# A graph network on one Trainium2 core: four side jobs of the kernel put beside other stages

## The chip, the cores and the metric

The kernel runs on one core of one Trainium2 chip. The core has five engines that run their own instruction streams and meet at semaphores: TensorE (PE; its weight loads are listed as PEld), VectorE (DVE), ScalarE (ACT), GpSimd (POOL) and SyncE (SP). The metric is the device time of one execution, in microseconds (us); lower is better.

## The reference, cut to what matters

There are N = 3125 nodes with D = 256 features and 53125 edges sorted by destination. Two layers are added to the node features `x`.

Layer 0 adds a graph network `gnn`, a hyperbolic mix `mix` and a mixture of eight experts:

```python
x0 = x * gate(x, query); h = concat(x0, query, x * query)
h = relu(rgat(h, W1)); h = h + relu(rgat(h, W2)); h = relu(rgat(h, W3))   # rgat: below
gnn = normalize(h @ proj_w + proj_b + x0)
ft = o @ w_res * factor_of_norm(o) + b_res        # last step of the mix: a row times one factor, plus a bias
mix = ft * min(tanh(|ft|), 1 - 1e-5) / |ft|
x = x + gnn + mix;  x = x + experts(layernorm(x))
# rgat: xw = h @ W[r];  alpha = segment_softmax(leaky(xw[type, dst] @ Q + xw[type, src] @ K), dst)
#       out[n] = sum over edges into n of alpha * xw[type, src] + b
```

Layer 1 adds a weighted sum of `support[dst]` over the edges grouped by source node, an attention mix, and a feed-forward block on only half of the nodes:

```python
weights = layernorm(x) @ wr + br                  # one number per node
sel = top_k(weights, int(0.5 * N))[: k - 1]       # ranks of 3125 numbers
y[sel] = (gelu(xl[sel] @ w1 + b1) @ w2 + b2) * weights[sel];  x = x + xl + y
```

## The kernel before, in words

Nodes are cut into 25 tiles of 125 (`NT` = 25, `TP` = 125), edges into 416 chunks of 128 (`CH` = 416). The program is a row of stages (`stage`, L141), each of which ends with a barrier over all engines, so a stage starts only when the slowest engine or transfer of the one before is through. A stage in which POOL issued transfers also ends with a reset of POOL's queue. The stages that matter here, in order:

- `rs_` (`row_starts`, L389): for each node the position of its first edge. DVE first finds the tile number `hi` of each edge's destination by 13 comparisons of 128x800 and 13 sums (L415, L416), then writes one-hot blocks of the tile number (`one_hi`, L419, all 13 parts first) and of the place in the tile (`one_lo`, L425, 13 parts of 128x4000 in two buffers). PE multiplies each part by 32 small products (L446) and two more give prefix sums (L450, L451).
- `g1w_` (`load_projection`, L1667): the first projection's weights are loaded and 48 small products (L1696, 96 records) fold the attention vectors into them. An object is run `beside` this: its PE part comes before these products in PE's order, its DVE part ahead of the last copy on DVE. Here it is `Buckets` (L459), which sorts the edges by source tile: a beginning (L480 to L495), 25 counts (L499), offsets from two PE products (L502 to L505, L543, L544), then 25 times four steps on 128x416 in a software pipeline: mark (L510), running count (L517), own (L524), place (L531). Its results are `rec` (4 numbers for each edge) and `rec_at` (where each record goes). A second block of the stage follows from 285 us.
- `g1t_`: the first projection. For each of 25 tiles: DVE normalises (`norm`, L1799), PE turns it, the gate is computed (PE, ACT, DVE), PE multiplies (L1885, 8 products of 512 columns, and L1893, 4 of 16 columns), DVE adds constants and SP stores. PE's order per visit is turn(t), half of the rows of t-1, gate of t, the other half, keys. Beside it, POOL scatters the first 200 of the 416 chunks of edge records (`RecordScatter`, L559, `EARLY_RECS`).
- `m0a_`, `m0b_` (`mix0`): the mix. In both POOL gathers keys (L660); in `m0b_` a loop over the tiles runs on PE, ACT and DVE, and after it a tail: the floor and root of the norms (L1576, L1512), 25 biases (L1584, DVE), 25 squares (L1518, ACT), root and tanh (L1520, L1522), 25 scalings (L1594, DVE) and 25 stores of `fx` by SP (L1465).
- `s1_`, `s2_`, `s3_` (`edge_softmax`, L673): softmax over the edges, mostly a chain on DVE from the load of `q_rows` (L712) to the last copy (L821). Then `a1_`, `a2_`, `a3_` (`edge_layer`): 416 gathers by POOL (L998), a mask by DVE (L1012), PE and ACT; `a3_` ends with `OutputTail`, which loads `fx` and adds it to `x` in five pieces (L1190) between 25 adds (L1192).
- `mor_` and the experts: POOL scatters the other 216 records (40 in `mor_`, 22 with each of eight experts), ahead of each expert's store (L2427).
- `a4_` (`source_sums`), `l5_` (statistics), `dw_` (`depth_weights`, L3012): 25 norms and weighted sums on DVE, one at a time (L3041, L3043), the weights stored to memory and read back to every partition (`w_rows`), 74 comparisons that count ranks (L3057, L3059, L3061). `f2_` (`feed_forward`, L2880): weights loaded by SP (L2904 to L2906), then for each tile turn (L2982), first product (L2993, 16 of them), gelu (L2971), second product (L3002, 8 of them), and on DVE three steps (L2947, L2949, L2953) that need the ranks through `coef`; SP stores.

## Time and profile before

| | us |
|---|---|
| median of three runs | 5451.91 (5448.27 to 5456.3) |
| the profiled execution | 5467.52 |
| its span | 5465.7 |
| busy: PE, DVE, ACT, POOL | 3486.9 (64%), 2719.3 (50%), 1461.6 (27%), 2976.9 (54%) |

The profile lists, for one execution, the instructions of each engine with start and duration. In a view in order of time a row is: start, duration, engine, line, operation, output<-inputs, shape, count, and in brackets the idle time before it and what ended it. In a view by groups a row is: line, engine, operation, names, shape, count | busy us, mean ns | idle time before, releaser. In a view by stretches a row is: start:end, length, then busy us of PE, PEld, DVE, ACT and POOL, each with its count of instructions, the granted clock of PE (1.00 is the higher of two levels, 2.4 GHz; 0.50 is 1.2 GHz), the busy share of the DMA engines, and GB/s. A float32 product of PE is listed as two records. "SPq" and "POOLq" are the sequencers of those engines, and "PEq L147" or "POOLq L147" as a releaser is the end of the stage before.

### The profile page before, as it was taken

To read this page: it belongs to the slowest core of one execution; us is meant where nothing else is said; L and a number is where in the kernel's file an instruction comes from. 1 tells how busy PE (TensorE), PEld (TensorE's weight loads), DVE (VectorE), ACT (ScalarE), POOL (GpSimd) and SP (SyncE) were. 2 spreads that over 40 slices of the span, in tenths; PEclk is the share of its full clock that TensorE was granted. 3 is DMA by queue.
4 is the path that set the end of the run, shared out by engine and by line. 5 is a ranking of instruction groups with operands and counts; after the bars stand their busy time and mean duration, and the time that the engine had idled before them with its cause. 6 is when DMAs were issued, how large, how long until landed. Compare 5 with 4: busy or idle time off the path is not lost. (4 is left out here: it accounts for less than half of the span.)

```text
span 5465.7 us, 72808 instructions
## 1 busy us (share of the span) xinstructions
PE 3486.9 (64%) x19586; PEld 2849.4 (52%) x19586; DVE 2719.3 (50%) x6407; ACT 1461.6 (27%) x3112; POOL 2976.9 (54%) x3068
## 2 busy tenths in 40 slices
PE   0589546632888879058886834444397479998139
PEld 0455535522777745057776833334254257776038
DVE  5932257748666446476663553334001535655552
ACT  0011232320444401034442012222011126664013
POOL 0067667731777677257775737773665117777000
PEclk9999779965999889579996655555699699999569
DMA  2122100011777544157774332221232113333100
GB/s 56 47 60 68 17 2 2 2 44 58 211 211 211 139 123 102 24 156 211 211 211 90 105 91 54 53 53 57 63 94 64 54 38 105 105 104 104 28 22 18
DMA packets 299521, 473.78 MB, mean 87 GB/s; under 512 B 131352, under 2 KB 180075, under 8 KB 298519
## 3 DMA queue, kind: packets, MB, share of 16 engines
q0 software_dynamic: 151008, 319.22, 22.0%
q1 hardware_dynamic: 132038, 131.51, 8.4%
q10 hardware_dynamic: 16130, 19.20, 1.1%
q8 instruction: 126, 2.06, 0.2%
q14 instruction: 219, 1.79, 0.1%
HBM read 406.16 MB, written 64.65 MB: 86 GB/s over the span
## 5 line engine op out<-in xcount | busy, mean ns | idle before, releaser
L998 POOL DMA_INDIRECT a_x<-table,row_src x1248 | 1182.1, 947 | 772.7 <-POOLq L147 393.1
L1047 PE MATMUL a_sums<-a_mask,a_x 128*128 128x128 f32 x7488 | 1083.5, 301 | 507.6 <-issue 349.9
L1047 PEld LDWEIGHTS a_sums<-a_mask,a_x 128*128 128x128 f32 x7488 | 975.5, 209 | 615.9 <-issue 376.5
L660 POOL DMA_INDIRECT gn_ex<-k_tab,row_src x800 | 777.3, 972 | 284.9 <-issue 245.5
L1012 DVE SCALAR_TENSOR_TENSOR a_mask<-a_iota,rel,gn_ex 128x512 f32<-128x512 f32 (+1 forms) x1248 | 708.6, 610 | 0.8 <-issue 0.5
L1060 ACT COPY gn_h_t<-a_sums 128x508 f32 x832 | 486.7, 585 | 584.8 <-PE a_sums L1047 584.6
L906 POOL DMA_INDIRECT a_x<-support,la_s_row x464 | 446.0, 961 | 166.8 <-issue 139.6
L559 POOL DMA_INDIRECT s_rec<-re_rec,re_rec_at x200 | 196.9, 984 | 363.1 <-POOLq L147 300.8
L1023 DVE TENSOR_TENSOR gn_h_t<-gn_h_t,a_sums 128x4 f32 x832 | 133.9, 161 | 358.3 <-ACT gn_h_t L1060 346.8
L958 PE MATMUL a_sums<-a_x,a_mask 128*125 128x256 f32 x928 | 265.6, 413 | 60.3 <-DMA a_x<-support,la_s_row 46.7
L2097 PE MATMUL p_rows<-w_w,gn_h_t 128*125 128x512 f32 (+1 forms) x800 | 263.4, 498 | 42.4 <-PEq L147 42.4
L559 POOL DMA_INDIRECT s_rec<-mo_late_rec,mo_late_at x216 | 211.5, 979 | 142.0 <-DMA mo_late_at<-late_at 66.2
L1023 DVE TENSOR_TENSOR w_h<-w_h,a_sums 128x1 f32 x416 | 64.8, 156 | 348.4 <-ACT w_h L1060 346.7
L958 PEld LDWEIGHTS a_sums<-a_x,a_mask 128*125 128x125 f32 x928 | 170.8, 200 | 117.4 <-DVE a_mask L917 52.6
L1060 ACT COPY w_h<-a_sums 128x127 f32 x416 | 110.6, 266 | 418.2 <-PE a_sums L1047 416.2
L2097 PEld LDWEIGHTS p_rows<-w_w,gn_h_t 128*125 128x125 f32 x800 | 155.1, 246 | 129.1 <-issue 129.1
L927 DVE TENSOR_TENSOR l_agg<-l_agg,a_sums 125x256 f32 x232 | 97.2, 419 | 207.3 <-PE a_sums L958 204.7
L2041 PE MATMUL p_kl_ps<-w_k,p_kl_hot 125*128 125x50 f32 (+1 forms) x896 | 157.3, 333 | 52.6 <-DVE p_kl_hot L2008 52.5
L2041 PEld LDWEIGHTS p_kl_ps<-w_k,p_kl_hot 125*128 125x128 f32 x896 | 149.5, 226 | 70.6 <-DVE p_kl_hot L2008 58.9
L2008 DVE TENSOR_SCALAR p_kl_hot<-p_kl_lo,part_col 125x512 f32<-125x512 f32 x112 | 55.6, 496 | 227.3 <-DMA p_kl_lo<-lo_rows 227.2
L2019 DVE SCALAR_TENSOR_TENSOR p_kl_own<-iota_row,hi_c,p_kl_ps 128x50 f32<-128x50 f32 (+1 forms) x448 | 116.0, 321 | 99.9 <-PE p_kl_ps L2041 99.7
L2081 ACT COPY p_out<-p_rows 125x1024 f32<-125x1024 f32 (+1 forms) x50 | 34.6, 692 | 460.3 <-PE p_rows L2097 460.3
(589 smaller groups left out, 6081.4 us busy)
## 6 DMA issues: line engine op xcount, KB each, us to landing
p_kl_lo<-lo_rows SPq DMA_DIRECT2D x112, 250.0 KB
a_x<-table,row_src POOLq DMA_INDIRECT x1248, 3.7
moe_w<-in_L_ffn_w SPq DMA_DIRECT2D x16, 1024.0 KB
gn_ex<-k_tab,row_src POOLq DMA_INDIRECT x800, 2.5
table<-g1t_rows SPq DMA_DIRECT2D x50, 250.0 KB
table<-p_out ACTq DMA_DIRECT2D x50, 250.0 KB
a_x<-support,la_s_row POOLq DMA_INDIRECT x464, 2.8
h_old<-gn_h_t SPq DMA_DIRECT2D x1, 6250.0 KB, 20.7
```

The costliest lines, as they stand in the source:

```text
L559: pool.indirect_dma_start(self.S.s_rec, bass.IndirectOffsetOnAxis(ap=self.rec_at[:, c:c + 1], axis=0), self.rec[:, c, :], None, bounds_che ...
L660: pool.indirect_dma_start(S.k_edge[:, c, 0:self.H], None, self.k_tab, bass.IndirectOffsetOnAxis(ap=S.row_src[:, c:c + 1], axis=0)).then_in ...
L906: pool.indirect_dma_start(x[s][:, u, :], None, table, bass.IndirectOffsetOnAxis(ap=S.s_row[:, c:c + 1], axis=0)).then_inc(landed[s], 16)
L958: last = pe.matmul(sums[:, v % SUMS, 0:width], mask[v % MASKS][:, u, :], x[s][:, u, :], start=(u == 0), stop=(u == PAIR - 1))
L998: pool.indirect_dma_start(x[v % BODY][:, u, :], None, table, bass.IndirectOffsetOnAxis(ap=S.row_src[:, c:c + 1], axis=0)).then_inc(landed[ ...
L1012: last = dve.scalar_tensor_tensor(mask[v % MASKS][:, u], iota[:, 0:P].unsqueeze(1).broadcast_to([P, H, P]), S.rel[:, c:c + 1], S.ex[:, c, ...
L1023: dve.tensor_tensor(at, at, sums[:, c % SUMS, 0:H * P].rearrange("p (h n) -> p h n", h=H)[:, :, 0:1], ALU.add).then_inc(added, 1)
L1047: last = pe.matmul(sums[:, c % SUMS, h * P:(h + 1) * P], x[v % BODY][:, u, h * HID:(h + 1) * HID], mask[v % MASKS][:, u, h, :], start=True ...
L1060: nc.scalar.copy(out[:, :, bass.ds(first + 1, P - 1)], sums[:, c % SUMS, 0:H * P].rearrange("p (h n) -> p h n", h=H)[:, :, 1:P]).then_inc( ...
L2019: last = dve.scalar_tensor_tensor(self.own[g % 2][:, u], block, S.hi_c[:, c:c + 1], at, ALU.is_equal, ALU.mult)
L2041: last = pe.matmul(self.ps[g % 2][:, u // 2, u % 2, 0:self.BLOCKS * self.H], self.hot[g % 2][:, u * P:(u + 1) * P], self.k[:].rearrange("p ...
L2097: last = pe.matmul(ps[s][:, r, 0:width], S.h_t[:, c, t * TP:(t + 1) * TP], w[:, c, r, :], start=(c == 0), stop=(c == CHUNKS - 1))
```

## The change

- `row_starts` becomes the class `RowStarts` and runs `beside` `load_projection` in `g1w_`, in the place of `Buckets`. The stage `rs_` is gone. `hi` comes from a product, two conversions and two corrections, 11 instructions in all with the beginning, in place of 26. `one_hi` is made part by part with `one_lo`.
- `Buckets` runs inside the tile loop of `g1t_`, which is now unrolled: beginning with visit 0, five counts with each of visits 1 to 5, the two PE products with visit 6, offsets with 7, three of the 25 quadruple steps with each of visits 8 to 17. SP stores all of `rec` and `rec_at` to memory before the store of the last tile.
- No scatter runs in `g1t_`. 88 run in each of `s1_` and `s2_`, from records that SP loads ahead of `q_rows`; 240 (not 216) remain for the experts' stages: 40 and 25 with each expert.
- The tail of the mix leaves `m0b_`, where `fx` is stored tile by tile as the projection gives it. The root, the biases, squares, factors and the addition to `x` run as single steps inside the chunk loop of `a3_` (`OutputTail.vector_step`, `scalar_step`).
- `dw_` and `f2_` become one stage `df_`. All 25 norms are kept, sums and norms alternate on DVE, 25 additions run while the weights travel out and back, then the ranks. PE and ACT run the whole feed-forward from the first norm on, ACT copies each result out, and after the ranks DVE adds `b2` and multiplies by `coef` tile by tile. The weights are loaded by SP at the start of `a4_`.

```diff
-EARLY_RECS = 200
+EARLY_RECS = 176
...
+    def vector_part(self, dve, n):
+        S = self.S
+        if n == 0:
+            self.st = Steps(dve, self.step)
+            st = self.st
+            st(dve.memset(self.ones_t[:], 1.0))
+            st(dve.tensor_scalar(self.before[:], S.iota_row[0:TP, 0:TP], S.part_col[0:TP, 0:1], None, ALU.is_gt))
+            st(dve.tensor_scalar(self.fix[:], S.dst_c[:], 1.0 / TP, None, ALU.mult))
+            st(dve.tensor_copy(self.near[:], self.fix[:]))
+            st(dve.tensor_copy(self.hi[:], self.near[:]))
+            st(dve.scalar_tensor_tensor(self.lo[:], self.hi[:], float(-TP), S.dst_c[:], ALU.mult, ALU.add))
+            st(dve.tensor_scalar(self.fix[:], self.lo[:], 0.0, None, ALU.is_lt))
+            st(dve.tensor_tensor(self.hi[:], self.hi[:], self.fix[:], ALU.subtract))
+            st(dve.tensor_scalar(self.fix[:], self.lo[:], float(TP), None, ALU.is_ge))
+            st(dve.tensor_tensor(self.hi[:], self.hi[:], self.fix[:], ALU.add))
+            st(dve.scalar_tensor_tensor(self.lo[:], self.hi[:], float(-TP), S.dst_c[:], ALU.mult, ALU.add))
+        if self.FIRST <= n < self.LAST:
+            b, BL = n - self.FIRST, self.BL
+            c = slice(b * BL, (b + 1) * BL)
+            if b >= 2:
+                dve.wait_ge(self.counted, b - 1)
+            dve.tensor_tensor(self.one_hi[b % 2][:], self.hi[:, c].unsqueeze(2).broadcast_to([P, BL, NT]),
+                              S.iota_row[:, 0:NT].unsqueeze(1).broadcast_to([P, BL, NT]), ALU.is_equal).then_inc(self.made, 1)
+            dve.tensor_tensor(self.one_lo[b % 2][:], self.lo[:, c].unsqueeze(2).broadcast_to([P, BL, TP]),
+                              S.iota_row[:, 0:TP].unsqueeze(1).broadcast_to([P, BL, TP]), ALU.is_equal).then_inc(self.made, 1)
...
+    def tensor_part(self, pe, n):
+        if self.FIRST < n <= self.LAST:
+            b = n - self.FIRST - 1
+            pe.wait_ge(self.made, 2 * b + 2)
+            for c in range(self.BL):
+                last = pe.matmul(self.ps[:, 0:NT], self.one_lo[b % 2][:, c, :], self.one_hi[b % 2][:, c, :],
+                                 start=(b == 0 and c == 0), stop=(b == self.PARTS - 1 and c == self.BL - 1))
+            last.then_inc(self.counted, 1)
...
+    def vector(self, dve, n):
+        if n == 0:
+            self.st = Steps(dve, self.step)
+            self.begin(dve, self.st)
+        for t in range(5 * (n - 1), 5 * n):
+            if 0 <= t < NT:
+                self.count_tile(dve, t)
+        if n == 7:
+            self.offsets(dve, self.st)
+        for step in range(3 * (n - 8), 3 * (n - 7)):
+            for behind, phase in ((3, self.place), (2, self.take), (1, self.count_up), (0, self.mark)):
+                if n >= 8 and 0 <= step - behind < NT:
+                    phase(dve, step - behind)
+        if n == 18:
+            dve.wait_ge(self.placed, NT)
+            dve.tensor_copy(self.S.rec_at[:], self.at[:]).then_inc(self.ready, 1)
...
+            def _(pool):
+                if records is not None:
+                    pool.wait_ge(rec_in, 32)
+                    scatter(pool, range(at.stop - at.start))
+                    scatter.finish(pool)
...
+                    sp.dma_start(rec[:], S.all_rec[:, at, :]).then_inc(rec_in, 16)
+                    sp.dma_start(rec_at[:], S.all_at[:, at]).then_inc(rec_in, 16)
...
+            @block.sync
+            def _(sp):
+                last_stage.load(sp)
...
+    BIAS, FACTOR, ADD = 24, 80, 96
...
+        if self.BIAS <= v < self.BIAS + 2 * NT and (v - self.BIAS) % 2 == 0:
+            t = (v - self.BIAS) // 2
+            if t == 0:
+                dve.wait_ge(self.fx_in, 32)
+            dve.scalar_tensor_tensor(self.fx[:, t, :], self.fx[:, t, :], f3[:, t:t + 1], self.mb[:], ALU.mult,
+                                     ALU.add).then_inc(self.biased, 1)
+        if v == self.FACTOR:
+            dve.wait_ge(self.squares, NT)
+            dve.tensor_scalar(ss4[:], ss4[:], MIN_NORM * MIN_NORM, None, ALU.max).then_inc(self.floor4, 1)
+        if v == self.FACTOR + 8:
+            dve.wait_ge(self.root4, 2)
+            after(dve, dve.reciprocal(ss4[:], ss4[:]), self.step, 3)
+            after(dve, dve.scalar_tensor_tensor(f4[:], f4[:], MAXNORM, ss4[:], ALU.min, ALU.mult), self.step, 4)
+        if self.ADD <= v < self.ADD + 2 * NT and (v - self.ADD) % 2 == 0:
+            t = (v - self.ADD) // 2
+            dve.scalar_tensor_tensor(self.S.x[:, t, :], self.fx[:, t, :], f4[:, t:t + 1], self.S.x[:, t, :], ALU.mult, ALU.add)
...
-            if t % PART == 0:
-                at = slice(t, t + PART)
-                dve.tensor_tensor(self.S.x[:, at], self.S.x[:, at], self.fx[:, at], ALU.add)
...
-                    st = Steps(dve, f4_step)
-                    dve.wait_ge(n3_copied, NT)
-                    dve.tensor_scalar(ss3[:], ss3[:], MIN_NORM * MIN_NORM, None, ALU.max).then_inc(f3_in, 1)
-                    dve.wait_ge(f3_root, 1)
-                    st(dve.reciprocal(ss3[:], f3[:]))
-                    st(dve.scalar_tensor_tensor(f3[:], f3[:], ATANH_MAX, ss3[:], ALU.min, ALU.mult))
-                    dve.wait_ge(proj_copied, NT)
-                    with dve.Fori(0, NG) as i:
-                        for u in range(GROUP):
-                            t = i * GROUP + u
-                            dve.scalar_tensor_tensor(tile(S.fx, t), tile(S.fx, t), col(f3, t), bres[:], ALU.mult,
...
-            scatter = RecordScatter(S, b, S.rec, S.rec_at)
...
-                    scatter(pool, range(EARLY_RECS))
-                    scatter.finish(pool)
...
+                    unrolled((0, norm), (2, halves), (1, gate_it), (2, keys), (0, lambda i, u: buckets.vector(dve, u)), lag=3)
...
+                    def records(i, u):
+                        if u == NT - 1:
+                            sp.wait_ge(buckets.ready, 1)
+                            sp.dma_start(S.all_rec, S.rec[:]).then_inc(late_kept, 16)
+                            sp.dma_start(S.all_at, S.rec_at[:]).then_inc(late_kept, 16)
...
+                edge_softmax(nc, S, f"s{layer}_", S.q_at, HEADS, ahead,
+                             records=((layer - 1) * EARLY_RECS // 2, layer * EARLY_RECS // 2))
...
+                sp.wait_ge(weighed, 1)
                 sp.dma_start(w_dram.rearrange("(t p) -> p t", p=TP), w[:],
                              allow_slow_non_contiguous=True).then_inc(spread_in, 16)
                 sp.wait_ge(spread_in, 16)
                 sp.dma_start(w_rows[:], spread(w_dram, TP)).then_inc(spread_in, 16)
+                for t in range(NT):
+                    sp.wait_ge(made, t + 1)
+                    sp.dma_start(out[t * TP:(t + 1) * TP, :], result[:, t, :]).then_inc(stored, 16)
...
+                for t in range(NT + 1):
+                    if t < NT:
+                        dve.tensor_scalar(xa[:, t, :], S.x[:, t, :], S.ln_r[:, t:t + 1], S.ln_b[:, t:t + 1], ALU.mult,
+                                          ALU.add).then_inc(normed, 1)
+                    if t:
+                        dve.wait_ge(normed, t)
+                        if t > 1:
+                            dve.wait_ge(scored, t - 1)
+                        dve.tensor_tensor_reduce(junk[:], xa[:, t - 1, :], L.wr[:], 1.0, 0.0, ALU.mult, ALU.add,
+                                                 score[:, t - 1:t]).then_inc(scored, 1)
+                dve.wait_ge(scored, NT)
+                dve.tensor_scalar(w[:], score[:], L.br[:, 0:1], None, ALU.add).then_inc(weighed, 1)
...
+                for t in range(NT):
+                    dve.tensor_tensor(S.x[:, t, :], S.x[:, t, :], xa[:, t, :], ALU.add).then_inc(based, 1)
+                dve.wait_ge(weighed, 1)
                 dve.wait_ge(spread_in, 32)
...
+                st(dve.tensor_tensor(coef[:], rank[:, 0], w[:], ALU.mult))
+                dve.wait_ge(based, NT)
+                for t in range(NT + 1):
+                    if t < NT:
+                        dve.wait_ge(f_kept, t + 1)
+                        dve.tensor_tensor(result[:, t, :], result[:, t, :], L.b2[:], ALU.add).then_inc(biased, 1)
+                    if t:
+                        dve.wait_ge(biased, t)
+                        dve.scalar_tensor_tensor(result[:, t - 1, :], result[:, t - 1, :], coef[:, t - 1:t], S.x[:, t - 1, :],
+                                                 ALU.mult, ALU.add).then_inc(made, 1)
...
+                turn(0)
+                for t in range(NT + 1):
+                    if t < NT:
+                        hide(t)
+                    if t + 1 < NT:
+                        turn(t + 1)
+                    if t:
+                        project(t - 1)
```

## Rows read from the trace of the kernel before

**Rows 1.** Stretches: us, busy PE, PEld, DVE, ACT, POOL, granted clock, DMA share.

```profile
311.00:400.00 89.00, 89.00 (x390) 53.75 (x389) 21.43 (x55) 14.51 (x45) 67.89 (x69) 1.00 0.28 67
744.00:1160.00 416.00, 279.56 (x1650) 243.40 (x1650) 291.67 (x425) 119.89 (x274) 316.27 (x320) 0.87 0.07 2
1216.00:1340.00 124.00, 26.42 (x136) 23.40 (x135) 96.16 (x91) 8.39 (x6) 0.00 (x0) 0.50 0.17 48
3230.00:3755.00 525.00, 247.15 (x832) 192.31 (x832) 175.98 (x834) 110.64 (x416) 393.39 (x416) 0.50 0.26 66
5101.00:5264.00 163.00, 0.00 (x0) 0.00 (x0) 124.43 (x235) 0.00 (x0) 0.00 (x0) 0.50 0.05 11
5290.00:5460.00 170.00, 167.69 (x1146) 155.69 (x1146) 39.13 (x92) 69.63 (x215) 0.00 (x0) 1.00 0.06 18
```

**Rows 2.** Groups by line, stage `rs_`: busy us, mean ns, idle before.

```profile
L425 DVE TENSOR_TENSOR rs_one_lo<-rs_lo,iota_row 128x4000 bf16<-128x4000 f32 x13 | 55.1, 4317 | 0.0
L446 PE MATMUL rs_deg_ps<-rs_one_hi,rs_one_lo 128*125 128x25 bf16 x416 | 46.6, 263 | 67.1 <-DVE rs_one_lo L425 67.1
L419 DVE TENSOR_TENSOR rs_one_hi<-rs_hi,iota_row 128x800 bf16<-128x800 f32 x13 | 11.8, 985 | 0.0
```

**Rows 3.** Order of time on DVE, `rs_` and `g1w_` (between: 100 bucket steps).

```profile
102.67 0.11 DVE L408 MEMSET rs_zero_b<- 128x64 uint32 x1 [0.84 <-PEq L147]
...
227.28 0.38 DVE L510 TENSOR_SCALAR g1w_bu_hot<-g1w_bu_tile_no 128x416 f32<-128x416 f32 x1
...
283.69 0.59 DVE L531 TENSOR_TENSOR g1w_bu_at<-g1w_bu_at,g1w_bu_own 128x416 f32<-128x416 f32 x1
...
284.61 0.25 DVE L1705 COPY g1w_wqk<-g1w_wqk_ps 128x96 f32<-128x96 f32 x1
```

**Rows 4.** Groups by line, `g1w_` and `g1t_`: small products on PE.

```profile
L1696 PE MATMUL g1w_wqk_ps<-g1w_qk,g1w_w_t 128*128 128x8 f32 x96 | 20.6, 361 | 0.0
L1893 PE MATMUL g1t_qk_ps<-g_wqk,g1t_x 128*125 128x16 f32 x100 | 14.7, 260 | 0.0
```

**Rows 5.** Order of time, end of `g1t_` and first of `m0a_`.

```profile
548.79 0.33 SPq L1912 DMA_DIRECT2D k_tab<-g1t_k_rows  x1
...
560.13 0.97 POOL L559 DMA_INDIRECT s_rec<-re_rec,re_rec_at  x1 [0.30 <-issue]
572.87 0.42 SPq L1297 DMA_DIRECT2D m0a_wconv<-in_conv_w  x1
```

**Rows 6.** Order of time, end of `m0b_` and first of `s1_`.

```profile
1156.58 0.94 POOL L660 DMA_INDIRECT gn_ex<-k_tab,row_src  x1 [0.30 <-issue]
...
1182.84 22.47 SPq L1465 DMA_DIRECT2D fx_rows<-kg_fx  x25
1215.78 0.32 SPq L712 DMA_DIRECT2D s_q_rows<-q_at  x1
```

**Rows 7.** Order of time on POOL: first gathers after the ends of `m0a_`, `a1_`.

```profile
743.75 0.94 POOL L660 DMA_INDIRECT gn_ex<-k_tab,row_src  x1 [12.30 <-POOLq L147]
...
1930.75 0.99 POOL L660 DMA_INDIRECT gn_ex<-k_tab,row_src  x1 [7.71 <-POOLq L147]
```

**Rows 8.** Order of time, last step of `s1_` and first gather of `a1_`.

```profile
1336.31 3.07 DVE L821 COPY gn_ex<-s_rows_ps 128x1664 f32<-128x1664 f32 x1 [5.07 <-PE s_rows_ps L864]
1342.40 0.94 POOL L998 DMA_INDIRECT a_x<-table,row_src  x1 [184.88 <-POOLq L147]
```

**Rows 9.** Groups by line, the end of `a3_` on DVE.

```profile
L1190 DVE TENSOR_TENSOR x<-x,a_ot_fx 125x1280 f32<-125x1280 f32 x5 | 7.4, 1484 | 0.0
```

**Rows 10.** Groups by line on POOL, eight experts.

```profile
L2427 POOL DMA_DIRECT2D expert_out<-moe_out x8 | 6.4, 806 | 62.1 <-DVE moe_out L2418 62.1
```

**Rows 11.** Order of time, `dw_` and `f2_`.

```profile
5159.12 3.47 DVE L3059 TENSOR_SCALAR_CACHE_REDUCE dw_big<-dw_w_rows,dw_weight 125x3125 f32<-125x3125 f32 x1 [22.95 <-DMA dw_w_rows<-depth_weights]
...
5274.68 0.65 PE L2982 MATMUL f_turn<-ident,f_xa 125*128 125x125 f32 x2 [197.11 <-DVE f_xa L2928]
...
5461.21 0.48 DVE L2953 SCALAR_TENSOR_TENSOR f_res<-f_f_ps,coef,f_res 125x256 f32<-125x256 f32 x1 [4.69 <-PE f_f_ps L3002]
```

More of the change, by code:

```diff
@@ L533, in vector @@
[L533 to L544 removed]
+        st(dve.scalar_tensor_tensor(self.off[:], self.ps[:, 0:NT], -1.0, self.off[:], ALU.add, ALU.add))
@@ L547, with tensor @@
+    def tensor(self, pe, n):
+        if n == 6:
+            pe.wait_ge(self.counted, NT)
+            pe.matmul(self.ps[:, 0:NT], self.before[:], self.count[:], start=True, stop=True)
+            pe.matmul(self.ps[:, NT:2 * NT], self.S.ones[:], self.count[:], start=True, stop=True).then_inc(self.summed, 1)
 class RecordScatter:
@@ L1408, in _ @@
                 def _(pe):
[L1409 removed]
+                    pe.wait_ge(weights_in, 144)
                     def turn(i, u):
```

541 lines of the change are left out of this document (236 added, 305 removed).

## The prediction, made before the changed kernel was run

> **What bounds the kernel now.** Every stage ends in a barrier, so the span is a sum of stages, and in each the question is which engine is last. I read the view by stretches first, then the groups by line inside a stage, then the order of time at its ends. Five stages matter. (1) `rs_` is a chain on DVE with PE waiting behind it: the one-hot blocks take 55.1 and 11.8 us, PE's 416 products 46.6 us between them [rows 2]. (2) `g1w_` is DVE again, until 284.86 [rows 3]. PE's 96 records there take 20.6 us and are hidden [rows 4]. (3) `g1t_` is PE: 89.0 of 89.0 us busy at granted clock 1.00, with DVE at 21.4 [rows 1]. Its end, though, belongs to POOL's scatters: SP issues its last store at 548.79, the last scatter goes out at 560.13, and the next stage begins at 572.87 [rows 5]. (4) The tail of `m0b_` follows the last gather at 1156.58, and its stores run until 1205.31 [rows 6]. (5) `dw_` leaves PE at 0.00 for 163 us, and the stage after it has PE at 167.7 of 170 [rows 1]. These two run one after the other and needn't. In the softmaxes POOL is idle for 124 us, DVE busy for 96 [rows 1]. In `a3_` POOL sets the pace with 416 gathers in 525 us, 1.26 us each, DVE at 176 [rows 1].
>
> **Part by part, against the profiled execution (5467.52 us).** It stands 15.6 us, 0.29%, above the median of 5451.91. The saving is taken off both.
>
> A. *Rows' starts into `g1w_`.* Before, from 102.67 to 284.86 [rows 3]. After: the eleven opening instructions, nine of them on 128x416. The cheapest and dearest of that size in the rows are 0.38 and 0.59 us [rows 3], so the nine take 3.4 to 5.3, and with the two small ones I put the opening at 5.0 us. Then 13 parts of 0.91 + 4.24 us (11.8/13, 55.1/13 [rows 2]) = 67.0. PE's 32 products of a part take 46.6/13 = 3.6 us and run beside the next part; only the last 3.6 are exposed. The copy of the counts and two pairs of prefix products: 1.4 (estimate, four records of about 0.25 plus two semaphores). In PE's order the 96 weight-folding records come behind all this, and the cover they had is gone: 20.6 us in the open [rows 4]. Last copy 0.25. Together 97.9 against 182.2: **-84.3**. Bounds: if the 96 records ran at the pace of the tile loop's 16-column ones, 14.7/100 = 0.147 instead of 0.215 each [rows 4], -91; with 3 us more for the opening, -81. I take 0.215, since it is the row of this instruction. The loads of the weights were landed before PE's first of these and have more time now.
>
> B. *Buckets into the tile loop, scatters out.* A tile is 42 records on PE, of which 390 fill 89.0 us: 9.6 a tile, and I use 9.7 [rows 1]. DVE has 21.4 us in 89, so 2.3 a tile. The heaviest visits (8 to 17) add three bucket steps: (284.28 - 227.28)/25 = 2.28 us each [rows 3], 6.8 together. 9.2 fits under 9.7, with little room. The counts (five of 0.5) fit easily. The opening, about 7 us on DVE, stands ahead of the second tile's norm, which PE wants before that is through: +2 (0 to +7). The whole record store (0.85 MB) is issued ahead of the last tile's stores, at a DMA share of 0.28 [rows 1]: 0 to +2. The end: last store at 548.79, +2 for the opening, +2.5 to land (estimate), +4.2 for three stage exits. For that last number: the last `fx` store goes out by 1205.31 and `s1_` starts at 1215.78, 10.5 us, the store's backlog and landing included [rows 6], so 4.2 is at the low side and 8 a bound. So about 557.5 against 572.87 [rows 5]: **-15** (-18 to 0).
>
> C. *The mix's tail out of `m0b_`.* The end is then set by the last gather, issued by 1157.52 [rows 6]. After the last gather of `m0a_` the next one came 12.30 us later, in the next stage [rows 7]; SP starts 0.6 earlier than POOL. So `s1_` starts at about 1169.2 instead of 1215.78: **-46.5** (-42 to -48). The stores of `fx` now go out under the loop, SP having nothing else.
>
> D. *88 scatters in each of two softmaxes.* The pitch of scatters is 0.97 + 0.30 = 1.27 us [rows 5], or 416/320 = 1.30 beside a DVE that is 70% busy [rows 1]; 88 take 112 to 115 us. They start when the records are there, about 4 us into the stage, and end at 116 to 119, before DVE's last step, which ends 123.6 us in (1339.38 - 1215.78) [rows 6, 8]. POOL's last transfers then need 7.7 us to the next stage (`a1_` [rows 7]) against 3.0 from DVE's end to the first gather now [rows 8]. So 124 to 127 on one side, 126.6 on the other: nearly level. SP's two loads ahead of `q_rows` delay DVE's chain by about 1.5, and the reset of the queue adds some 0.5. I take **+4** for both, from 0 to +14 (12.30 instead of 7.7 after the last scatter).
>
> E. *Tail steps into `a3_`.* 25 biases, 25 squares and 25 additions of about 0.5 us on DVE or ACT, at most one of each in two pairs of chunks, beside gathers of 1.26 us each; DVE has 349 us of 525 free [rows 1]. They cost nothing as long as DVE keeps ahead; if it fell behind, up to +5. The five additions of 1.48 us go [rows 9]; four of them lie in the way of the tile adds: **-3.4**.
>
> F. *Three more scatters per expert.* 3.8 us, where POOL waits 62.1/8 = 7.8 us for the expert's result (the first of these waits longer) [rows 10]: 0, up to +3. The loads of the last feed-forward ahead of `a4_`'s gathers: 0, up to +3.
>
> G. *One last stage.* It starts where `dw_` did, near 5101.7 [rows 1]. PE needs the first norm only, 0.5 us, then the same 186.5 us that it took from 5274.68 to 5461.21 [rows 11]: until 5288.8. Then ACT's copy, DVE's addition and multiplication, three times some 0.45 with gaps: 5290.3. The last store took 4.0 us from DVE's end (5461.69) to the end of the span (5465.7): 5294.3. **-171.4**. The cover: DVE's own chain is 25 norms and sums, some 22 us, the weights' round trip, 23 us (22.95 of it was idle [rows 11], and now hides the base additions), ranks from 5159.12 to the stage's end near 5264 [rows 1, 11], 105 us, so 5252; then 20 waiting tiles at about 0.95 make 5271, 17 us before PE is through. If that cover went, the end would be DVE's. Bounds -163 to -174.
>
> Sum: -84.3 - 15 - 46.5 + 4 - 3.4 - 171.4 = **-316.6**. The profiled execution would take 5150.9; the median 5135.3.
>
> **A rule against it.** Beside a DVE 70% busy, mostly with two-input work, a gather of `m0b_` took 316.3/320 = 0.99 us, against 393.4/416 = 0.95 in `a3_` [rows 1]: 4% for POOL. The Trainium skill ("GPSIMD Engine Reference", section 1, Specifications) says that POOL's SBUF interfaces are shared with VectorE and that they contend when a DVE instruction has two SBUF inputs; as a full lock this would stop the scatters under the softmax's chain. By the row that is 4% and is in D's bounds; the rival below prices the full lock.
>
> **The rivals.** *R1: the exposed products run faster.* After `rs_`'s products PE is warm and they take 0.147 each: 6.5 us less, 5129. For it: the tile loop's row; against: that row is of back-to-back full-width work, and in `g1w_` the slow pace held for all 20.6 us [rows 4]. *R2: DVE becomes the bound in `g1t_`.* 0.5 us of margin a tile, and the steps stand in one queue with the gate's and the keys' steps, for which PE waits. If each of the ten heavy visits loses 1 to 2 us: +10 to +20, 5145 to 5155. If nothing hides (6.8 x 10 + 2.5 x 5 = 80 us): 5215. That would also be the case of a change that only moves the buckets and saves nothing by it. *R3: the end is DVE's.* If the ranks or the round trip take 17 us more than now, each further us counts; or the softmax's end is POOL's at 12.30: +10, 5145. *R4: POOL is locked out while DVE works.* Then 88 scatters take 113 + 96 us: +80 for each softmax, 5295. *R5, slower than before: the same lock reaches the gathers of `a3_`,* whose DVE gets more work in every visit. Its price must exceed 317 us over 176 scatters and 416 gathers, 0.53 us each: from a pitch of 1.80 on instead of 1.27, the kernel is slower. No row of POOL shows more than 1.30.
>
> **How the numbers follow.** Forecast as summed: 0.60. R1: 0.10. R2: 0.16 small, 0.03 in full. R3: 0.05. R4: 0.03. R5: 0.02. No change at all (moves of this size cancelling): 0.01. The likeliest gives 5135; the forecast's own bounds, -335 to -285 with few of them together, are 5117 to 5167. With R1 and the small R2, 5115 to 5168 holds about 8 in 10. Within 0.2% of before is about what a measurement of this kernel can tell from no change; faster by more 0.97, within it 0.01, slower 0.02.
>
> **What would show it.** A: `g1w_`'s first block lasts 98 us, with DVE's one-hot parts at 5.15 and PE's 96 records at the end, DVE idle for about 22 us before its last copy. B: `g1t_` tiles at 9.7 us in the middle; at 11 R2 is right. C: 12 us between the last gather of `m0b_` and `s1_`. D: DVE still ends the softmax. G: PE busy for 186 us in a row from the stage's start, DVE idle behind PE at its end. Wrong it would be if POOL's pitch beside DVE rose above 1.4, or if PE in the last stage waited for DVE or ACT.

## The result, and the profile after

The changed kernel took 5215.37 us (median of four, 5208.42 to 5221.59), the one before in the same comparison 5450.09 (5447.16 to 5456.3). The ratio is 0.9568 [0.9551, 0.9584]: 234.7 us less. The forecast was 5135 with a range up to 5168, so the result lies 47 us outside it. The profiled execution took 5217.36 with a span of 5215.6, 250.1 below the span before.

Every stage ends in a barrier, so the two traces can be laid side by side by the time at which the first instruction of each stage starts (one engine's, or a transfer command of SP):

| stage | before | after | difference | forecast |
|---|---|---|---|---|
| `rs_` and `g1w_` | 198.5 | 112.8 | -85.6 | A -84.3 |
| `g1t_` | 271.7 | 260.6 | -11.1 | B -15 |
| `m0a_` | 170.3 | 169.9 | -0.4 | 0 |
| `m0b_` | 472.6 | 426.7 | -45.9 | C -46.5 |
| `s1_`, `s2_` | 125.9, 125.6 | 158.9, 160.6 | +68.0 | D +4 |
| `a1_` to `a2_` with the projections | 1709.2 | 1704.1 | -5.1 | 0 |
| `s3_` | 53.1 | 53.5 | +0.4 | 0 |
| `a3_` | 557.2 | 558.5 | +1.3 | E -3.4 |
| experts' stages, to `la_` | 513.1 | 514.1 | +1.0 | F 0 |
| `la_` to `l5_` | 801.9 | 800.6 | -1.3 | 0 |
| `dw_` and `f2_` | 364.0 | 192.4 | -171.6 | G -171.4 |

Almost the whole miss is one row, D. The stretches, in the columns of [rows 1] and in the same order of stages (the softmax cut in two where DVE's chain ends):

```profile
311.00:400.00 89.00, 89.00 (x393) 54.03 (x392) 67.44 (x140) 14.74 (x46) 0.00 (x0) 1.00 0.24 69
647.00:1063.00 416.00, 287.58 (x1650) 251.28 (x1650) 291.89 (x425) 119.96 (x275) 314.81 (x320) 0.84 0.08 10
1073.00:1198.00 125.00, 26.58 (x136) 23.58 (x136) 96.44 (x91) 9.63 (x7) 100.44 (x71) 0.51 0.19 51
1198.00:1232.00 34.00, 0.00 (x0) 0.00 (x0) 0.12 (x1) 0.00 (x0) 17.04 (x18) 0.50 0.02 2
5024.00:5208.00 184.00, 183.09 (x1247) 171.32 (x1246) 144.57 (x300) 70.92 (x250) 0.00 (x0) 0.98 0.09 25
```

In `g1t_` DVE went from 21.4 to 67.4 us in 89 and PE still never stops: the buckets are hidden. In the last stage PE is busy for 183 of 184 us with DVE at 144.6 beside it. In the softmax DVE does what it did before (96.4 against 96.2 us busy), but POOL got only 71 scatters out beside it and 18 more follow, with every other engine idle. One of the 18 is counted in both stretches.

The block that now ends with the folding products, in order of time; it answers to [rows 3, 4]:

```profile
179.64 20.63 PE L1763 MATMUL g1w_wqk_ps<-g1w_qk,g1w_w_t 128*128 128x8 f32 x96
200.31 0.26 DVE L1772 COPY g1w_wqk<-g1w_wqk_ps 128x96 f32<-128x96 f32 x1 [18.86 <-PE g1w_wqk_ps L1763]
```

The end of the softmax and the start of the next stage, in order of time; it answers to [rows 8]:

```profile
1194.83 3.07 DVE L869 COPY gn_ex<-s_rows_ps 128x1664 f32<-128x1664 f32 x1 [5.07 <-PE s_rows_ps L912]
...
1219.23 0.98 POOL L593 DMA_INDIRECT s_rec<-s_rec,s_rec_at  x1 [0.30 <-issue]
...
1231.88 0.29 DVE L1078 COPY a_iota<-iota_row 128x128 f32<-128x128 f32 x1 [33.99 <-PEq L155]
```

DVE's last step ends at 1197.90, 125.0 us into the stage (123.6 before). The last scatter ends at 1220.21, and DVE idles 33.99 us for the barrier. The scatters of this stage as a group by line:

```profile
L593 POOL DMA_INDIRECT s_rec<-s_rec,s_rec_at x88 | 117.5, 1335 | 43.7 <-issue 26.5 <-DMA s_rec_at<-all_at 17.2
```

and those of the experts' stages:

```profile
L593 POOL DMA_INDIRECT s_rec<-mo_late_rec,mo_late_at x200 | 196.6, 983 | 71.3 <-issue 60.6 <-POOLq L155 10.7
```

The same instruction takes 1335 ns here and 983 there. 58 of the 88 are below 1.05 us, 9 above 2. The stage's own loads are not what slows them: while these run and DVE waits for `q_rows`, a scatter takes 0.98, in order of time on POOL and DVE:

```profile
1083.98 0.98 POOL L593 DMA_INDIRECT s_rec<-s_rec,s_rec_at  x1 [0.30 <-issue]
...
1086.84 3.46 DVE L773 TENSOR_TENSOR_SCAN s_q_all<-inside,s_q_rows 104x512 f32<-104x512 f32 x3 [12.55 <-DMA s_q_rows<-q_at]
```

What stands beside the long ones, in order of time:

```profile
1105.37 4.42 DVE L789 TENSOR_TENSOR s_q_all<-s_q_all,s_q_rows 104x4096 f32<-104x4096 f32 x1
1105.90 4.75 POOL L593 DMA_INDIRECT s_rec<-s_rec,s_rec_at  x1 [0.30 <-issue]
...
1117.15 2.29 DVE L799 TENSOR_TENSOR s_rowed<-s_rows_ps,s_q_all 104x2048 f32<-104x2048 f32 x1
1118.28 0.98 POOL L593 DMA_INDIRECT s_rec<-s_rec,s_rec_at  x1 [0.30 <-issue]
...
1119.48 2.29 DVE L800 SCALAR_TENSOR_TENSOR s_rowed<-s_rowed 104x2048 f32<-104x2048 f32 x1
1119.56 3.06 POOL L593 DMA_INDIRECT s_rec<-s_rec,s_rec_at  x1 [0.30 <-issue]
```

While DVE adds two SBUF tiles of 104x4096 for 4.42 us, one scatter is out for 4.75 and ends 0.86 us after DVE. At 1119.48 the same happens with 3.06. Between them an addition of 2.29 us that takes one input from PSUM lets a scatter pass in 0.98. Sorted by the DVE step beside them, 15 scatters beside steps of 2.29 or 4.42 us lose 19.8 us together, 12 beside the running maxima and sums (`TENSOR_TENSOR_SCAN`, mostly 1.2 us, two inputs) lose 9.7, and all others 1.5.

The end of the last stage, in order of time; it answers to [rows 11]:

```profile
5208.90 0.37 ACT L3069 COPY l_agg<-df_f_ps 125x256 f32<-125x256 f32 x1 [3.08 <-PE df_f_ps L3108]
...
5209.64 0.88 DVE L3046 SCALAR_TENSOR_TENSOR l_agg<-l_agg,df_coef,x 125x256 f32<-125x256 f32 x2
```

### The profile page after: what moved, and what is told of

Same layout as the page of the kernel before. It is cut to its first block and busy times, and to the rows that moved or that the text cites. A ratio compares the mean times of both kernels' runs of the same rounds, so it can differ in the third digit from the quotient of the medians.

```text
span 5215.6 us, 71651 instructions
## 1 busy us (share of the span) xinstructions
PE 3494.7 (67%) x19586; PEld 2858.9 (55%) x19586; DVE 2674.5 (51%) x6352; ACT 1453.0 (28%) x3128; POOL 3038.8 (58%) x3068
## 5 line engine op out<-in xcount | busy, mean ns | idle before, releaser
L593 POOL DMA_INDIRECT s_rec<-mo_late_rec,mo_late_at x240 | 236.8, 987 | 147.2 <-issue 72.2
L689 POOL DMA_INDIRECT q_at<-gn_q_node,gn_start_row x25 | 30.0, 1200 | 483.5 <-issue 483.5
L593 POOL DMA_INDIRECT s_rec<-s_rec,s_rec_at x176 | 235.0, 1335 | 81.2 <-issue 53.0
```

The costliest lines, as they stand in the source:

```text
L593: pool.indirect_dma_start(self.S.s_rec, bass.IndirectOffsetOnAxis(ap=self.rec_at[:, c:c + 1], axis=0), self.rec[:, c, :], None, bounds_che ...
```

## The experiments

The kernel before was timed again beside each group of runs: 5450.09 us beside the changed kernel, 5458.01 beside experiments 1, 2, 3 and 5, 5456.56 beside 4, 6, 7 and 8. So a difference between medians of two groups can be some 8 us off, and the stages of the traces are the firmer reading.

**1. The kernel before, traced a second time.** No edit.

> The kernel before, unchanged, for a second trace of it. The profiled execution of before stood 17.4 us above its median, that of the changed kernel 2.0 above its own, so the two traces differ by 250.1 us and the medians by 234.7. If the difference was that execution's: this trace is nearer to 5450, and one stage that moves data (m0b_, the gathers of a1_ to a3_, or moe) is shorter by some 15 us in it. If it is the profiling: it stands at 5465 again, with every stage as in the first trace.

The stretch of `m0b_` in it, in the columns of [rows 1]:

```profile
741.00:1148.00 407.00, 266.93 (x1650) 231.39 (x1650) 292.16 (x427) 120.09 (x276) 311.00 (x316) 0.90 0.07 2
```

It took 5448.45 us. Of the 19 us by which its span is shorter, 9.8 lie in `m0b_`, which took 462.8 instead of 472.6 (the expectation of experiment 7 has both 0.5 lower): PE needs 266.9 us for the same 1650 records at granted clock 0.90, against 279.56 at 0.87 [rows 1], and its last product ends 406.9 us into the stage, not 416.7. The trace of experiment 8, where `m0b_` is as before, has 469.4 with PE's end at 413.6. In all three the stage ends 55.8 to 55.9 us after PE's last product. So the length of `m0b_` before hangs on PE, and on a clock that differs from one execution to the next. After the change it doesn't: the six traces of kernels with the whole change have 426.7 to 427.8 us, with PE at 270.2 to 291.5 busy, and each ends 13.9 to 14.2 us after the last gather.

**2. Four kinds of DVE step beside scatters.**

> The changed kernel with extra DVE work in s1_ and s2_, after DVE's last step and beside POOL's last 25 or so scatters: three additions with both inputs in SBUF (104x2048), three scalings with one SBUF input (104x4096), three additions with one input in PSUM and one in SBUF (104x2048), three copies from SBUF (104x2048). The extra work changes no value that is used. Theory L (lock by kind: POOL can't issue an indirect transfer while a DVE instruction with two SBUF inputs runs, and gets on when that instruction ends): the three or four scatters beside the first additions take 1.5 to 2.7 us, those beside the other nine instructions stay at 0.98 us. Rival B (any busy DVE slows POOL): scatters beside all four kinds are longer. Rival M (the scatters were slowed by the weights' load in the first 30 us of the stage and by memory traffic): none beside the extra work is longer than 1.1 us. Time: L +3 to +8 us over the changed kernel, M 0, B +10 to +20.

```diff
                 dve.tensor_copy(S.ex[:, :, 0:H].rearrange("p (k c) h -> p h k c", k=KB), rows_ps[:, :, :, 0:CK])
+                if records is not None:
+                    for _ in range(3):
+                        st(dve.tensor_tensor(bwd[:], fwd[:], bwd[:], ALU.add))
+                    for _ in range(3):
+                        st(dve.tensor_scalar(q_all[:], q_all[:], 0.5, None, ALU.mult))
+                    for _ in range(3):
+                        st(dve.tensor_tensor(bwd[:], rows_ps[0:CK], fwd[:], ALU.add))
+                    for _ in range(3):
+                        st(dve.tensor_copy(bwd[:], fwd[:]))
```

5235.02 us in one run, 19.7 above the changed kernel's median; `s1_` and `s2_` take 169.0 and 171.0, 10.1 and 10.4 more. That is more than the +3 to +8 of L and lies in the range that B had. The added steps stand where POOL works off its last scatters; in order of time on both engines (DVE's three of a kind are one row):

```profile
1199.15 6.92 DVE L872 TENSOR_TENSOR s_q_all<-s_q_all 104x2048 f32<-104x2048 f32 x3
1200.05 2.22 POOL L593 DMA_INDIRECT s_rec<-s_rec,s_rec_at  x1 [0.30 <-issue]
1202.58 2.03 POOL L593 DMA_INDIRECT s_rec<-s_rec,s_rec_at  x1 [0.30 <-issue]
1204.91 3.61 POOL L593 DMA_INDIRECT s_rec<-s_rec,s_rec_at  x1 [0.30 <-issue]
1206.11 6.95 DVE L874 TENSOR_SCALAR s_q_all<-s_q_all 104x4096 f32<-104x4096 f32 x3
1208.83 4.35 POOL L593 DMA_INDIRECT s_rec<-s_rec,s_rec_at  x1 [0.30 <-issue]
1213.09 6.94 DVE L876 TENSOR_TENSOR s_q_all<-s_rows_ps,s_q_all 104x2048 f32<-104x2048 f32 x3
1213.48 0.98 POOL L593 DMA_INDIRECT s_rec<-s_rec,s_rec_at  x1 [0.30 <-issue]
...
1218.62 0.98 POOL L593 DMA_INDIRECT s_rec<-s_rec,s_rec_at  x1 [0.30 <-issue]
1219.91 1.52 POOL L593 DMA_INDIRECT s_rec<-s_rec,s_rec_at  x1 [0.30 <-issue]
1220.07 3.75 DVE L878 COPY s_q_all<-s_q_all 104x2048 f32<-104x2048 f32 x3
1221.73 2.20 POOL L593 DMA_INDIRECT s_rec<-s_rec,s_rec_at  x1 [0.30 <-issue]
```

Additions with two SBUF inputs (2.29 us each, 0.03 us apart): one scatter begins in each; the first two end 0.85 and 0.86 us after the end of their addition. Scalings with one input: the third scatter, begun at 1204.91 in the last addition, ends 0.12 us after the first scaling, the next one begins in the second, is not let through between second and third, and ends 0.12 us after the last. The three scalings of 104x4096 take 2.29 us each, as long as the additions of half the size, so DVE moves one input at double pace here. Additions with an input from PSUM: five scatters in a row at 0.98, nothing lost. Copies in SBUF (1.23 us each): 1.52 and 2.20, again past the gap between the second and the third, and each ending 0.12 or 0.13 us after a copy. `s2_` repeats each of these durations within 0.02 us. Neither B nor M gives such a pattern, for five scatters run free beside the third kind and the longest stand beside two others. L is right that the kind decides, but it named only two-input steps and forecast 0.98 beside the other nine; the one-input steps from SBUF to SBUF hold POOL at least as well, and this is why the run took longer than L had.

**3. Fewer scatters in each softmax.** 56 of the 176 go out at the end of `g1t_`, once the buckets are ready; 60 remain for each softmax.

> The changed kernel, but 56 of the 176 early scatters run in g1t_ as soon as the buckets are ready (visit 18, 391 us), and 60 in each of s1_ and s2_ instead of 88. Theory L: 66 scatters were through 118 us into s1_, so 60 end before DVE's chain does, POOL's drain of 7 to 8 us lies beside it, and each softmax stage takes 127 to 129 us instead of 158.9 and 160.6. In g1t_ DVE's steps are short (0.69 us at most), 56 scatters take 72 to 75 us and end near 465, so m0a_ starts within 2 us of 476.3. Total -62 us (-58 to -66) against the changed kernel, 5153. Rival M (memory traffic in the first 30 us slows them, whatever their number): the first 25 scatters keep their delay; softmax 130 to 140, total -40 to -60. Rival E (the long end of the softmax stages is the exit after POOL's transfers, not the scatters): the stages stay over 150.

```diff
+FIRST_RECS = 56
...
+                @block.gpsimd
+                def _(pool):
+                    pool.wait_ge(buckets.ready, 1)
+                    scatter(pool, range(FIRST_RECS))
+                    scatter.finish(pool)
...
-                             records=((layer - 1) * EARLY_RECS // 2, layer * EARLY_RECS // 2))
+                             records=(FIRST_RECS + (layer - 1) * (EARLY_RECS - FIRST_RECS) // 2,
+                                      FIRST_RECS + layer * (EARLY_RECS - FIRST_RECS) // 2))
```

5159.99 us (5151.76 to 5163.09), ratio 0.9455 [0.9437, 0.9472]: 55.4 below the changed kernel's median, and 63.3 below it when each is taken against the kernel before of its own group (298.0 less against 234.7 less). The forecast was 58 to 66. `s1_` and `s2_` take 127.4 and 127.3 us, 64.7 less together, and `g1t_` 2.7 more. The spans of the two traces differ by 56.4, since `a2_`, which the edit doesn't touch, took 605.6 against 597.7 in the changed kernel's trace (604.3 to 606.4 in the four other traces of kernels with the whole change). The groups by line on POOL, softmaxes and `g1t_`:

```profile
L594 POOL DMA_INDIRECT s_rec<-s_rec,s_rec_at x120 | 174.6, 1455 | 63.9 <-issue 36.0 <-DMA s_rec_at<-all_at 28.0
L594 POOL DMA_INDIRECT s_rec<-re_rec,re_rec_at x56 | 55.0, 981 | 409.1 <-DVE re_rec_at L515 392.3 <-issue 16.7
```

and the end of `s1_` in order of time on DVE:

```profile
1197.78 3.07 DVE L870 COPY gn_ex<-s_rows_ps 128x1664 f32<-128x1664 f32 x1 [5.07 <-PE s_rows_ps L913]
1203.57 0.29 DVE L1079 COPY a_iota<-iota_row 128x128 f32<-128x128 f32 x1 [2.72 <-PEq L156]
```

The lock is still there (1455 ns each), but POOL is through first: DVE idles 2.72 us before `a1_`, as in the kernel before (2.39). What cost 68.0 us was POOL's lateness and not a slower DVE. Rival E is out, and so is M, whose softmax was to stay at 130 to 140.

**4. Two-input steps cut by head.** The same sums, each in pieces of 104x512.

> The changed kernel with DVE's wide two-input steps in the softmaxes (fourteen of 104x2048 at 2.29 us, one of 104x4096 at 4.42 us) cut into pieces of 104x512, back to back, with the same result. Theory L (a scatter can't be issued during such an instruction and gets in at its end, between two of them): no scatter of s1_ takes longer than 2.0 us (now up to 4.75), those beside the cut steps 1.5 us; POOL is through about 4 us earlier, though DVE's chain is about 3 us longer: s1_ takes 153 to 157 us instead of 158.9. Rival C (POOL stays out while DVE's instructions follow each other without a gap, whatever their length): the long scatters stay at 2 to 4.75 us and the stage at 158 to 162.

```diff
+                def by_head(out, in0, in1, op):
+                    for h in range(out.shape[1]):
+                        last = dve.tensor_tensor(out[:, h], in0[:, h], in1[:, h], op)
+                    return last
...
-                st(dve.tensor_tensor(q_all[:], q_all[:], qr, ALU.add))
+                st(by_head(q_all[:], q_all[:], qr, ALU.add))
```

with thirteen more steps cut in the same way. 5202.32 us in one run, 13.1 below the changed kernel's median; `s1_` took 144.4 and `s2_` 145.8, 14.5 and 14.8 less. (`a2_`, not touched, took 8.4 more than in the changed kernel's trace.) In order of time, the addition of 104x4096 of before in eight pieces:

```profile
1109.02 4.91 DVE L770 TENSOR_TENSOR s_q_all<-s_q_all,s_q_rows 104x512 f32<-104x512 f32 x8
1109.55 1.02 POOL L593 DMA_INDIRECT s_rec<-s_rec,s_rec_at  x1 [0.30 <-issue]
1110.87 1.50 POOL L593 DMA_INDIRECT s_rec<-s_rec,s_rec_at  x1 [0.30 <-issue]
```

Beside the pieces a scatter takes 1.02 to 1.50, none in the stage more than 1.94, and the mean falls from 1335 to 1169 ns. DVE pays 3.4 us for it. POOL does get in between two pieces, so C falls for steps with two inputs (for the one-input steps of experiment 2 it held), and the gain of 14.5 us a softmax is more than L had put down (153 to 157 us for `s1_`). What is left of the lock, 16.4 us, stands mostly beside the steps that were not cut: 11.0 beside the `TENSOR_TENSOR_SCAN` steps. The work of DVE is the same; how long each step holds POOL decides.

**5. Folding products between the parts.**

> The changed kernel, but in g1w_ PE folds the attention vectors in twelve portions of four products between the parts of RowStarts, where it waits 1.55 us a part for DVE, instead of behind all of them. If the 20.6 us in the open were the lost cover and nothing else: a part becomes 3.6 + 1.72 = 5.3 us on PE against 5.15 on DVE, so the first block ends 18 us earlier (182 to 184 instead of 200.8), total -18 us (-15 to -20), 5197. If the products run slower in between the bf16 ones, or PE's mixing of the two kinds costs more than their sum: -5 to -12.

```diff
-            if beside is not None:
-                beside.tensor(pe)
-            pe.wait_ge(loaded, 96)
...
+                for n in range(beside.LAST + 5):
+                    if n == 3:
+                        pe.wait_ge(loaded, 96)
+                    if 3 <= n < 3 + len(pairs):
+                        fold(*pairs[n - 3])
+                    beside.tensor_part(pe, n)
```

The stage takes 100.1 us instead of 112.8. The median is 5210.31 (5206.67 to 5211.99), ratio 0.955 [0.9534, 0.9566]: 5 below the changed kernel's median, and 13.0 when each is taken against the kernel before of its own group. The two intervals overlap, so the gain is shown by the stage and not by the medians. In order of time on PE:

```profile
121.84 1.88 PE L1761 MATMUL g1w_wqk_ps<-g1w_qk,g1w_w_t 128*128 128x8 f32 x8 [5.53 <-DMA g1w_w<-in_W]
123.57 3.57 PE L471 MATMUL g1w_st_ps<-g1w_st_one_hi,g1w_st_one_lo 128*125 128x25 bf16 x32
126.98 1.85 PE L1761 MATMUL g1w_wqk_ps<-g1w_qk,g1w_w_t 128*128 128x8 f32 x8
```

The products fit in the 5.12 us of a part, so mixing the two kinds cost nothing. The first block became 13.5 us shorter, where 18 were forecast. The first row shows why: the weights landed only at 121.8, PE waited 5.53 us for them, and DVE then 4.23 for PE. Behind all parts, as in the changed kernel, the products never met this landing. From the first of eight records to the next product it is 1.73 us here, 0.216 each: they run no faster, though PE works without a gap.

**6. Both mends together.** Experiments 3 and 5 in one kernel.

> The changed kernel with both edits that gained: 56 scatters in g1t_ and 60 in each softmax, and the folding products between the parts of RowStarts. The two lie in different stages, so they should add: g1w_ 13 us shorter, the softmaxes 64 us, g1t_ 3 us longer. 5145 to 5155, that is -5 to -13 against the spread alone.

5147.19 us (5140.7 to 5149.92), ratio 0.943 [0.9417, 0.9442]. This is the best kernel of the case, 68.2 below the changed one, and 12.8 below the spread alone by the medians (309.4 below the kernel before of its group, against 298.0: 11.4). `g1w_` took 100.0, `g1t_` 263.6, `s1_` 127.5, `s2_` 127.3: the two mends add up.

**7. The mix's tail alone.** The kernel before with only the tail moved into `a3_`.

> The kernel before with one part of the change alone: the mix's tail taken out of m0b_ and put into a3_'s chunk loop. The first profile of before gave m0b_ 472.1 us, the second 462.3, since the tile loop in it is PE's and ended at 1160.9 in one and 1148.4 in the other, with a granted clock of 0.83 and 0.86; in the changed kernel m0b_ ended with POOL, 426.2 us. Theory P (the tail's worth depends on when PE's loop ended, and most executions are like the second): -31 to -38 us, 5417. If the first profile was typical: -42 to -47, 5407. a3_ costs +1 to +3 of it in both cases.

```diff
-            if t % PART == 0:
-                at = slice(t, t + PART)
-                dve.tensor_tensor(self.S.x[:, at], self.S.x[:, at], self.fx[:, at], ALU.add)
...
-                        sp.wait_ge(fx_made, t + 1)
+                        sp.wait_ge(proj_copied, t + 1)
```

5421.08 us against 5456.56 (5451.89 to 5467.11): ratio 0.9935 [0.9921, 0.9948], 35.5 less (28 to 43 by the interval). `m0b_` took 428.6 and `a3_` 561.2, 4.0 more than before and 1 more than forecast. C with E is therefore worth 35.5 in the median, where C alone gives 45.9 between the first two traces. Against the three traces of `m0b_` as it was (472.6, 462.8, 469.4) this one's 428.6 is 34 to 44 less.

**8. The last stage alone.** The kernel before with only `dw_` and `f2_` joined.

> The kernel before with one part of the change alone: dw_ and f2_ as one stage, and the last weights loaded in a4_. From the traces the end is 171.6 us nearer: 364.0 us from the start of dw_ before, 192.4 from the start of df_ after. -171 (-167 to -174), 5282. If the saving were given back elsewhere (a4_ slower by the loads, or PE slower because the clock fell): -150 to -165.

```diff
+                for t in range(NT):
+                    dve.tensor_tensor(S.x[:, t, :], S.x[:, t, :], xa[:, t, :], ALU.add).then_inc(based, 1)
+                dve.wait_ge(weighed, 1)
```

5284.7 us (5274.44 to 5292.44), ratio 0.9687 [0.9669, 0.9705]: 171.9 less (161 to 181 by the interval), against 171.4 forecast. In the trace the last stage took 192.2 us, and `a4_` with the loads 600.0 against 603.3: nothing was given back. That the medians agree to half a microsecond is luck, the stage is not.

## Why the prediction was wrong

The sum was to be -316.6 and the traces give -250.1, 66.5 short: D +64.0, E +4.7, B +3.9, F +1.0, C +0.6, A -1.3, G -0.2, and -6.2 from stages that the change doesn't touch, -5.1 of it from `a1_` to `a2_`.

**D, the step that failed.** The prediction took a scatter's pitch of 1.27 to 1.30 us for the softmax from [rows 1], with the words "beside a DVE that is 70% busy", and in the paragraph on the rule added that this DVE is busy "mostly with two-input work". The second statement was not read from a row, and it hid what mattered. The groups on DVE in `m0b_` of the kernel before, and then a stretch of it in order of time, were there to be read:

```profile
L1559 DVE RECIPROCAL m0b_cat_sq<-m0b_cat_sq 128x500 f32<-128x500 f32 x25 | 82.0, 3278 | 0.9
L1550 DVE RECIPROCAL m0b_r<-m0b_n 128x125 f32<-128x125 f32 x25 | 23.5, 941 | 9.4 <-ACT m0b_n L1494 9.4
L1560 DVE TENSOR_TENSOR m0b_vv<-m0b_vv,m0b_cat_sq 128x500 f32<-128x500 f32 x25 | 17.0, 680 | 0.9
```

```profile
911.02 3.28 DVE L1559 RECIPROCAL m0b_cat_sq<-m0b_cat_sq 128x500 f32<-128x500 f32 x1
912.10 0.95 POOL L660 DMA_INDIRECT gn_ex<-k_tab,row_src  x1 [0.30 <-issue]
...
914.33 0.68 DVE L1560 TENSOR_TENSOR m0b_vv<-m0b_vv,m0b_cat_sq 128x500 f32<-128x500 f32 x1
914.61 1.22 POOL L660 DMA_INDIRECT gn_ex<-k_tab,row_src  x1 [0.31 <-issue]
```

With a third group of reciprocals (L1534, 23.5 us) 129 of DVE's 291.7 us are reciprocals, and beside the one of 3.28 us gathers take 0.95. The steps with two SBUF inputs make up 127 us, less than half, and each is only 0.29 to 0.68 long; beside this one a gather takes 1.22. So the lock was visible in the kernel before, at some 0.25 us, and its size bounded by the length of the step that held it. In the softmax such steps last 1.2 us (the scans), 2.29 and 4.42 us. A mean over a stage (0.99 us a gather) hid it: what mattered was the kind and length of DVE's steps, not its busy share.

Term by term, `s1_` was to have 4 us to the first scatter, 113 for 88 of them and 7.7 after. It had 3.3, 144.0 (113.1 at the free pitch of 1.285, and 30.9 for the lock), and 11.6. `s2_` had 5.3, 144.0 and 11.3. Without the lock the two would have come out at 128.0 and 129.7 us, 6.2 above before together, where +4 was forecast: so 61.8 of the 64.0 are the lock. The pitch was 1.64, and the prediction had named a pitch above 1.4 as a sign that it is wrong. R4 named this mechanism at a chance of 0.03, but priced it as if all 96 us of DVE's work held POOL: +80 a softmax. The measured +33 and +35 lie between: only steps with two SBUF inputs, or one at double pace, hold it, and one that holds it costs a scatter only what of the step is left when it begins. The second half of R3, a softmax that ends with POOL, did come, but its +10 had only the exit in it. R5 came in small: `a3_`'s gathers went from 946 to 955 ns, far from its 0.53 us each.

The exit is a term of its own. The 7.7 us came from `a1_`'s gathers [rows 7]. At the end of `a1_` POOL's queue stands in a drain of only 3.4 us. After the scatters it is longer; by instructions of one line, nanoseconds and first start, in the changed kernel and in `m0b_` of the one before:

```profile
L747 POOLq DRAIN  x1: 7240/7240/7240, 1221.7 to 1221.7; - x1
```

```profile
L1456 POOLq DRAIN  x1: 8220/8220/8220, 1159.9 to 1159.9; - x1
```

The 12.30 of [rows 7] contains such a drain (7.89), and it was the upper bound of D; it should have been the value, and with the exits as measured D is the +6.2 above.

**The sum against both times.** "The saving is taken off both" the profiled execution and the median. The first trace had a slow `m0b_`, and C's saving contains that slowness (experiment 1). By medians the parts are A -85.6, B -11.1, C with E -35.5, D +68.0, G -171.9, together -236.1 (A, B and D from the two traces), and -234.7 was measured. With intervals of 7 to 10 us on C and G, so close an agreement is in part luck.

**B** was right in the middle of the stage: tiles keep a pitch of 9.70 us, R2 did not come. It was off by 3.9, 1.3 from a loop that ends 3.3 us later where +2 was put down, the rest from the end. SP's commands in order of time, inside the stage and at its end, where they answer to [rows 5]:

```profile
245.48 0.26 SPq L1976 DMA_DIRECT2D k_tab<-g1t_k_rows  x1
255.18 0.26 SPq L1976 DMA_DIRECT2D k_tab<-g1t_k_rows  x1
```

```profile
466.68 0.33 SPq L1976 DMA_DIRECT2D k_tab<-g1t_k_rows  x1
476.34 0.41 SPq L1402 DMA_DIRECT2D m0a_wconv<-in_conv_w  x1
```

9.7 us from the last store to the next stage, where 2.5 for the landing and 4.2 for the exits were put down. No row had either of the two terms by itself. [rows 6] had 10.5 for both, and the prediction called that an upper case.

**A** held, with its main parts: PE's 96 products take 20.63 us in the open, DVE idles 18.86 before its copy at 200.31, where 200.8 was forecast. The rest of -85.6 against -84.3 lies in the second block. R1 did not come: at the end of the block the products ran at 0.215 each, not 0.147, and no faster in experiment 5. The granted clock was 1.00 in this stretch (180 to 200 us), as it was in `g1w_` before (205 to 285), so the slow pace is not the lower clock. **C** held in the trace (426.7), but in part by luck: from the last gather to the next stage it is 13.9 us where 11.7 was forecast, and the last gather came 1.6 earlier. Its cause was misread too: the tail of before waited for PE's loop and not for the gathers, and with the second trace of before as the base the same step gives 36.1 instead of 45.9. **E**: the shorter tail gave 2.7 us, but POOL's 416 gathers take 4.0 more. The 43 gathers that begin beside one of DVE's added two-input steps take 1.05 and 1.07 us in the mean, all others 0.94 to 0.95; "they cost nothing" was the same blind spot as D, in small. **F** cost 1.0. **G** held to 0.2 us: ranks end at 5169.2, DVE works off the waiting tiles, then waits for ACT's copies, and PE sets the end; the first half of R3 did not come.

## What to carry to other kernels

Before POOL's indirect transfers are put beside DVE's work, list DVE's steps there by kind and length: in these traces those that read two inputs from SBUF, or copy or scale one within SBUF in float32, hold a transfer until they end, and a busy share says nothing about it. If they must share a stage, give POOL so few that it ends before DVE with the lock counted, or cut the long steps. And take a saving from the stretch that it removes only after a second trace of the same kernel has shown how much that stretch varies by itself.

## What the runs showed of the hardware

**What holds a scatter.** Two SBUF inputs: a scatter of 0.98 us takes up to 4.75 beside a step of 4.42, and ends 0.85 to 0.86 us after the step (a gather of `m0b_` 0.82). DVE does not pay: from the first `TENSOR_TENSOR_SCAN` of `s1_` to the end of its last copy it needs 111.1 us beside the scatters and 110.9 without them. One input, SBUF to SBUF, float32: up to 4.35, ending 0.12 us after the step, and the gap between two such steps may not be enough to get in. An input from PSUM, or a reciprocal of 3.28 us: 0.95 to 0.98, no cost. The Trainium skill ("GPSIMD Engine Reference", section 1, Specifications) has both kinds in its line on the shared interfaces, the one-input kind as DVE's two-port mode; the traces agree with both. The Trainium skill ("SBUF — State Buffer", section "SBUF: two separate sides") calls the pair an exclusive lock that the first comer keeps for its whole instruction, for two SBUF inputs only against a GpSimd instruction that reads SBUF. The rows above agree where DVE comes first (the scatter reads its records and places from SBUF). Where the scatter comes first they don't: the one at 1219.91 in experiment 2 began 0.16 us before the first copy and was held to the copy's end all the same, and no row has a DVE step that a scatter held up. The Trainium skill ("SBUF — State Buffer", section "A bandwidth-pool intuition that's wrong (but worth ruling out)") gives some 115 ns from DVE's end for the waiting side; 0.12 to 0.13 us after the one-input steps agrees with that, 0.85 to 0.86 after the two-input steps does not. The likely reading is that a scatter takes the lock at more than one place of its 0.98 us: two-input steps seem to hold it near its start, after which it needs some 0.86 us, and one-input steps near its end. In the softmax of the changed kernel the scatter of 1113.75 ended 0.86 us after the addition of 1112.50, though the next such addition began 0.03 us after that one. No run was made to separate the two places.

**The drain at a stage's end.** POOL's queue stands 4.63 us after 56 scatters, 4.95 after 60, 7.24 after 88: 0.082 for each. That doesn't carry over: it stands 7.40 after the 200 of `g1t_` before, 8.22 after the 320 gathers of `m0b_`, 3.4 after the 441 transfers of `a1_`. It is part of every exit of a stage that ends with POOL's transfers. It is not the landing of the last ones: the kernel waits for that first (`scatter.finish`), the last packet of the scatters in `s1_` starts at 1220.97, and the stretch of the drain, in the columns of [rows 1], has no DMA:

```profile
1221.65:1228.90 7.25, 0.00 (x0) 0.00 (x0) 0.00 (x0) 0.00 (x0) 0.00 (x0) 0.50 0.00 0
```

What it does, and what sets its length, stays open.
